# Causal attention with far global keys: only near and diagonal key blocks in the main loop, global keys and queries in tiles of their own

### Which function is being tuned?

```python
local_ok = (rel <= 0) & (rel >= -(lw - 1))            # rel = key - query, lw = 128
key_global = (k_idx % gs == 0)[None, :]               # gs = 64
query_is_global = (q_idx % gs == 0)[:, None]
allowed = (local_ok | key_global | query_is_global) & (rel <= 0)
scores = jnp.where(allowed, scores, jnp.float32(-1000000000.0))
w = jax.nn.softmax(scores, axis=-1)
out = jnp.einsum('bhtk,bhkd->bhtd', w, v)
```

### What was edited?

The main loop of the first attention now takes only the diagonal block and the block before it: key columns per query block are 128, 256, 256, 256, and query columns per key block 256, 256, 256, 128. The global keys that lie further back, none to four for a query block, are appended as extra columns of the score rows, by a second short product. For their weights each unit makes one tile: 32 keys (every eighth of the first 256) of four heads down the partitions against the last 256 queries, masked, exponentiated on ScalarE and multiplied with their own values. Queries at multiples of 64 are worked out apart: once a sequence, one tile of 16 heads x 8 queries against all 512 keys, softmax included, and its result replaces those columns of the output.

```diff
-MASKS = [("diag8", 8), ("reach", T), ("reached", T), ("window", P + WINDOW), ("windowed", P + WINDOW)] + [
+MASKS = [("diag8", 8), ("reach", 2 * P + 4), ("reached", 2 * P), ("far_keys", 2 * P), ("all_keys", T), ("window", P + WINDOW), ("windowed", P + WINDOW)] + [
...
-    allowed["reach"] = np.concatenate([allowed[n] & (q >= 0) & (k >= 0) for n in ("far", "far", "near", "causal")], 1)
-    allowed["reached"] = np.concatenate([(allowed[n] & (q >= 0) & (k >= 0)).T for n in ("causal", "near", "far", "far")], 1)
+    allowed["reach"] = np.concatenate([allowed["near"], allowed["causal"], q + k[:, :4] >= 0], 1)
+    allowed["reached"] = np.concatenate([allowed["causal"].T, allowed["near"].T], 1)
+    key, ahead = 8 * (q % 32), np.arange(2 * P)[None, :]
+    allowed["far_keys"] = (key % 64 == 0) & (key < np.where(ahead < P, P, 2 * P))
+    allowed["all_keys"] = np.arange(T)[None, :] <= 64 * (q % 8)
...
-        def swapped_phase(tag, oT, proj, s_mask, t_mask, prev, rope=False):
+        def swapped_phase(tag, oT, proj, s_mask, t_mask, prev, rope=False, far=False):
 
             NU, LAG = NB * HP, 2
             s_cols = [min(prev, t * P) + P for t in QUARTERS]
+            n_far = [2 * (t - 1) if far and t > 1 else 0 for t in QUARTERS]
             t_cols = [min(P + prev, T - j * P) for j in QUARTERS]
...
+                if far:
+                    w, m = divmod(k - 8 - LAG, 8)
+                    if 0 <= w < NU and m in (3, 5):
+                        found.append(("keys" if m == 3 else "keys_values", w))
+                    for name, lag in (("gs", 9), ("exp", 10), ("gt", 13), ("ga", 16), ("sum", 20), ("go", 52)):
+                        b, m = divmod(k - lag, 8 * HP)
+                        if 0 <= b < NB and m == 0:
+                            found.append((name, b))
...
+                    vg, vk = pair("vg", HP, DH + 1), pair("vk", 32)
+                    etk = pair("etk", 2 * P)
+                    gq, gmax, ge, gt = (sb(tag + n, [P, w], F32, c) for n, w in (("gq", P), ("gmax", 1), ("ge", T), ("gt", T)))
+                    ga, gden, gown, gpick = (sb(tag + n, [P, w], F32, c) for n, w in (("ga", H * (DH + 1)), ("gden", 1), ("gown", P), ("gpick", 8)))
...
-                                    pe.matmul(s_bank(("s", k, n))[:, 0:w], identb[:, :], M(s_mask)[:, P + prev - w:P + prev], start=True, stop=False,
+                                    pe.matmul(s_bank(("s", k, n))[:, 0:w + more], identb[:, :], M(s_mask)[:, P + prev - w:P + prev + more], start=True, stop=False,
                                               skip_group_check=True)
...
-                                    pe.matmul(s_ps[S_AT["s", k, n] % 3][:, 0:w], a[u % 2][rows(h), q * P:(q + 1) * P],
-                                              kT[u // HP % 2][rows(h), (q + 1) * P - w:(q + 1) * P], start=False, stop=True,
-                                              skip_group_check=True).then_inc(s_full, 1)
+                                    mm = pe.matmul(s_ps[S_AT["s", k, n] % 3][:, 0:w], a[u % 2][rows(h), q * P:(q + 1) * P],
+                                                   kT[u // HP % 2][rows(h), (q + 1) * P - w:(q + 1) * P], start=False, stop=True,
+                                                   skip_group_check=True)
+                                    if n_far[q]:
+                                        mm = pe.matmul(s_ps[S_AT["s", k, n] % 3][:, w:w + n_far[q]], a[u % 2][rows(h), q * P:(q + 1) * P],
+                                                       kT[u // HP % 2][rows(h), 0:n_far[q] * 64:64], start=False, stop=True, skip_group_check=True)
+                                    mm.then_inc(s_full, 1)
...
+                        def far_keys(u):
+                            o_ps = t_bank(("keys", u))
+                            pe.matmul(o_ps[:, 0:2 * P], identb[:, :], M("far_keys"), start=True, stop=False, skip_group_check=True)
+                            for h in range(HP):
+                                mm = pe.matmul(o_ps[rows(h), 0:2 * P], kx[u % 2][rows(h), 0:2 * P:8], up[u % 2][rows(h), 2 * P:T],
+                                               start=False, stop=True, skip_group_check=True)
+                            mm.then_inc(t_full, 1)
+                        def far_values(u):
+                            pe.wait_ge(v_ready, u + 1)
+                            pe.wait_ge(t_taken, T_AT["keys", u] + 1)
+                            for h in range(HP):
+                                pe.matmul(att[u % HP // 2][rows(h), 2 * P:T], vk[u % 2][rows(h), :], etk[u % 2][rows(h), :], start=False, stop=False,
+                                          skip_group_check=True)
+                        def all_keys(name, b):
+                            if name == "gs":
+                                o_ps = s_bank((name, b))
+                                pe.wait_ge(gq_ready, b + 1)
+                                pe.matmul(o_ps[:, :], gq[:, :], kT[b % 2][:, :], start=True, stop=False)
+                                pe.matmul(o_ps[:, :], identb[:, :], M("all_keys"), start=False, stop=True).then_inc(s_full, 1)
+                            elif name == "gt":
+                                o_ps = t_bank((name, b))
+                                pe.wait_ge(exp_done, b + 1)
+                                for j in QUARTERS:
+                                    mm = pe.transpose(o_ps[:, j * P:(j + 1) * P], ge[:, j * P:(j + 1) * P], ident)
+                                mm.then_inc(t_full, 1)
+                            elif name == "ga":
+                                o_ps = t_bank((name, b))
+                                pe.wait_ge(t_taken, T_AT["gt", b] + 1)
+                                for j in QUARTERS:
+                                    mm = pe.matmul(o_ps[:, 0:H * (DH + 1)], gt[:, j * P:(j + 1) * P], v[b % 2][:, j, :, :, :].rearrange("p h r w -> p (h r w)"),
+                                                   start=(j == 0), stop=(j == NT - 1))
+                                mm.then_inc(t_full, 1)
+                            else:
+                                o_ps = s_bank((name, b))
+                                pe.wait_ge(own_ready, 2 * b + 2)
+                                pe.matmul(o_ps[:, 0:8], gown[:, :], gpick[:, :], start=True, stop=True).then_inc(s_full, 1)
...
+                            if n == "vg":
+                                o_ps = t_bank(("vg", b))
+                                for h in range(HP):
+                                    mm = pe.matmul(o_ps[rows(h), 0:32], xb[:, 0:2 * P:8], proj["v"][:, rows(h)], start=True, stop=True)
+                                mm.then_inc(t_full, 1)
...
-                                dve.tensor_reduce(nmax[u % 2][:, q, at:at + 1], src[:, 0:s_cols[q]], AX.X, ALU.max, negate=True).then_inc(s_taken, 1)
+                                dve.tensor_reduce(nmax[u % 2][:, q, at:at + 1], src[:, 0:s_cols[q] + n_far[q]], AX.X, ALU.max, negate=True).then_inc(s_taken, 1)
...
+                        def all_keys(name, b):
+                            if name == "gs":
+                                src = full(("gs", b))
+                                if b > 0:
+                                    dve.wait_ge(exp_done, b)
+                                    dve.wait_ge(t_full, T_AT["gt", b - 1] + 1)
+                                dve.tensor_reduce(gmax[:, :], src[:, :], AX.X, ALU.max, negate=True).then_inc(top_found, 1)
+                                dve.wait_ge(top_found, b + 1)
+                                dve.tensor_scalar(ge[:, :], src[:, :], gmax[:, 0:1], None, ALU.add).then_inc(s_taken, 1)
+                            elif name == "sum":
+                                dve.wait_ge(t_taken, T_AT["ga", b] + 1)
+                                if b > 0:
+                                    dve.wait_ge(own_ready, 2 * b)
+                                dve.reciprocal(gden[:, :], ga[:, DH:DH + 1]).then_inc(gsum_ready, 1)
+                            else:
+                                src = full(("go", b))
+                                dve.wait_ge(s_taken, S_AT["num", b] + 1)
+                                dve.tensor_copy(oT[:, b * T:(b + 1) * T:64], src[:, 0:8]).then_inc(s_taken, 1)
...
+                                    src = full(("keys", n))
+                                    if n >= 2:
+                                        act.wait_ge(av_step, NT * (n - 1))
+                                    act.activation(etk[n % 2][:, :], src[:, 0:2 * P], ACT.Exp).then_inc(t_taken, 1)
+                                elif name == "exp":
+                                    act.wait_ge(s_taken, S_AT["gs", n] + 1)
+                                    act.activation(ge[:, :], ge[:, :], ACT.Exp).then_inc(exp_done, 1)
+                                elif name == "gt":
+                                    src = full(("gt", n))
+                                    if n > 0:
```

(97 more changed lines are left out.)

### What does the profiler show before the change?

How to read it: one execution, slowest core, us unless ns; L and a number is a source line. 1 busy time by engine, 2 the same in 40 slices (tenths; PEclk the granted TensorE clock), 3 DMA queues, 4 the chain that set the end, 5 groups by cost and what they waited for, 6 DMA issues and landing times. The chain is left out here.

```text
span 5037.9 us, 65548 instructions
## 1 busy us (share of the span) xinstructions
PE 4151.8 (82%) x20362; PEld 2144.7 (43%) x20424; DVE 3450.4 (68%) x9769; ACT 2032.0 (40%) x4211; POOL 1657.0 (33%) x1582
## 2 busy tenths in 40 slices
PE   7999967699988677877887887874599969998699
PEld 2333322255555235555565565552233323332344
DVE  3545543445533469999999999985598968999311
ACT  1333332233312334444444444442366646664333
POOL 1111100023200014444444444430377747776000
PEclk9999976699955777887787887876799989999799
DMA  1000000000000000000000000000122212221000
GB/s 81 1 1 1 1 1 0 0 2 2 2 1 0 5 0 1 1 1 1 1 1 1 1 1 1 1 1 0 38 68 67 68 39 70 68 66 56 0 6 11
DMA packets 42611, 84.04 MB, mean 17 GB/s; under 512 B 4560, under 2 KB 8656, under 8 KB 42064
## 3 DMA queue, kind: packets, MB, share of 16 engines
q1 hardware_dynamic: 42032, 73.68, 4.7%
q10 hardware_dynamic: 288, 6.73, 0.3%
HBM read 77.77 MB, written 2.62 MB: 16 GB/s over the span
## 5 line engine op out<-in xcount | busy, mean ns | idle before, releaser
L841 PE MATMUL bank<-a2kT,a2qx 128*128 128x32 f32 (+37 forms) x1024 | 509.4, 650 | 292.4 <-ACT a2ex L991 292.4
L968 DVE MATCH_REPLACE8 a2rest<-a2top,a2rest 128x40 f32<-128x40 f32 (+49 forms) x1440 | 600.1, 425 | 0.0
L1112 POOL TENSOR_TENSOR a2ex<-a2ex,a2rest 128x512 f32<-128x512 f32 (+5 forms) x264 | 321.8, 1247 | 798.2 <-ACT a2rest L1002 798.2
L964 DVE MAX8 a2top<-a2rest 128x8 f32<-128x40 f32 (+49 forms) x1440 | 520.1, 425 | 0.0
L865 PE MATMUL bank<-a2v,a2et 128*128 128x129 f32 (+10 forms) x2560 | 416.9, 297 | 25.8 <-ACT a2et L1013 25.6
L610 DVE TENSOR_REDUCE a0nmax<-bank 128x1 f32<-128x256 f32 (+3 forms) x512 | 231.3, 487 | 289.8 <-PE bank L528 289.2
L841 PEld LDWEIGHTS bank<-a2kT,a2qx 128*128 128x128 f32 x1024 | 242.7, 294 | 425.2 <-issue 285.1
L1013 ACT ACTIVATE a2et<-bank 128x512 f32<-128x512 f32 (+2 forms) x344 | 186.3, 566 | 528.2 <-PE bank L858 528.2
L865 PEld LDWEIGHTS bank<-a2v,a2et 128*128 128x128 f32 (+10 forms) x2560 | 336.7, 192 | 102.0 <-ACT a2et L1013 48.2
L680 ACT ACTIVATE a0et<-bank 128x256 f32<-128x256 f32 (+3 forms) x512 | 196.0, 434 | 406.6 <-PE bank L534 406.6
L1800 POOL TENSOR_TENSOR mbbu<-mbdtu,mbbs 128x1024 f32<-128x1024 f32 x128 | 299.5, 2353 | 125.7 <-DVE mbhs L1836 101.8
(11 more groups left out here) (465 smaller groups left out, 8525.8 us busy)
## 6 DMA issues: line engine op xcount, KB each, us to landing
mfbs<-mfb_rows SPq DMA_DIRECT2D x128, 256.0 KB, 3.2
mbbs<-mbb_rows SPq DMA_DIRECT2D x128, 256.0 KB, 3.3
wts<-w_dram ACTq DMA_DIRECT2D x1, 5995.0 KB, 19.7
xT<-xT_dram SPq DMA_DIRECT2D x1, 2048.0 KB, 25.5
out_dram<-t8xn SPq DMA_DIRECT2D x8, 256.0 KB, 2.3
cst<-consts_dram SPq DMA_DIRECT2D x1, 986.0 KB, 19.6
mask<-masks_dram SPq DMA_DIRECT2D x1, 804.0 KB, 21.1
f_wi<-ints_dram ACTq DMA_DIRECT2D x1, 576.0 KB, 4.6
```

Source lines behind the costliest of these rows:

```text
L841: pe.matmul(s_ps[k][:, at:at + w], qx[X % 2][:, n, :, :].rearrange("p h q -> p (h q)"), kT[X // NG % 2][:, 0:w], start=True, stop=False, s ...
L964: dve.max(top[p][:, r, n, :], tile_of(rest[p], k, at, i)).then_inc(found, 1)
L968: dve.match_replace(left, top[p][:, r, n, :], left, TAKEN).then_inc(replaced if r < ROUNDS - 1 else taken, 1)
L1112: pool.tensor_tensor(ex[X % 2][:, at], ex[X % 2][:, at], rest[X % 2][:, at], ALU.subtract).then_inc(kept, 1)
```

### What were the times without the change?

| | |
|---|---|
| median of 3 runs | 5047.94 us |
| profiled execution | 5039.65 us, span 5037.9 us |
| TensorE busy (matmuls) | 4151.8 us, 82% |
| VectorE busy | 3450.4 us, 68% |
| ScalarE busy | 2032.0 us, 40% |
| GpSimd busy | 1657.0 us, 33% |

### Did it help?

Change in run time: -1.4%.

The kernel took 4975.34 us (median; 4971.56 to 4981.25) against 5047.16 us before, a ratio of 0.9856 with a 95% interval of 0.984 to 0.9871: 71.8 us faster, where 18 us had been forecast. The profiled execution has a span of 4974.6 us, 63.3 us less than before; the profiled execution of before was itself 7.5 us shorter than its median.

A forecast was written before the change was run, and what follows sets the result against it. TensorE was taken to bound the first attention. Units falling by 1.9 us save 60 us over 32, global queries add 42 us over eight sequences: 18 us less, 5030 us, range 4980 to 5072.

The forecast's parts named there:

- TensorE sets the pace in the first attention: First attention before the change: TensorE busy 75.84 of 80 us at full granted clock, VectorE 40.50, ScalarE 28.19.
- A step costs its wider side, and the narrowing takes 3.9 us off a unit of eight steps: First attention's main loop: score products save 2.1 us, masks 1.3 us, value products 0.6 us less waiting; 3.9 us a unit.
- The work added inside the loop costs 2.0 us a unit: Per unit on TensorE: far-key tile 0.8 us, about half in a wait; its value products 0.6 us; short products 0.9 us.
- The global queries cost 5.3 us a sequence, with the delay of the maxima: Once a sequence: TensorE's products about 4 us, later maxima on VectorE about 1.3 us; 42 us over eight.
- The strongest way to the other side, short products that hold up their row group by 0.6 us a step: Short far products reload weights, 0.6 us a step instead of 0.22: 49 us more, 5079 us; slower by over 0.2%: 0.29.
- All sequences were counted alike: Whole first attention: 1.9 us off each of 32 units, 60 us; 5.3 us added to each of eight sequences, 42 us.

### Why was the prediction wrong?

The direction was right, the size was not: 18 us was forecast, 71.8 us came, and the time lay below the stated range of 4980 to 5072 us. In the traces the first attention, the one layer that was changed, ends 67 us sooner. **The main cause of the gain is the narrower score products, masks and value products: with them alone, and none of the work that was added for the far keys and the global queries, the kernel took 4925.36 us, and a unit of eight steps (four heads of one sequence) took 13.54 us instead of 17.36 us.** The work that was added gave back only part of that: the kernel with all of it takes 14.60 us a unit and 4975.34 us.

Point by point:

- *TensorE sets the pace in the first attention.* Right. It is busy 78.28 of 80 us in the changed kernel. The next stage starts at 606.2 us instead of 673.5 us, 67.3 us sooner, and the rest of the program lasts 4 us longer in the trace.
- *A step costs its wider side, and the narrowing takes 3.9 us off a unit of eight steps.* Right in size: 3.82 us with the narrowing alone. The Trainium skill, in "TensorE: Matmul & The Clock Gate", Part 3 on packing small matmuls, says that products on different row groups run at the same time; this trace agrees, with a score row's product and a score column's, on other row groups, both starting at 319.25 us and both shown as 0.48 us long.
- *The work added inside the loop costs 2.0 us a unit.* This was the first step that failed: it costs 1.06 us (14.60 us with it, 13.54 us without). The far-key tile was priced at about 1.0 us with its value products, waits taken off; with the tile left out a unit takes 0.57 us less. Its mask and four products fill 0.89 us, but a step with them is only 0.3 us longer, since TensorE had been waiting there for VectorE's maxima, 0.34 us in front of the second mask, and with the tile both masks go in behind one another. The short second products were priced at 0.22 us a step, by the part of an instruction's shown duration that doesn't depend on its columns; with them left out a unit takes 0.50 us less, 0.12 us a step. That part of the duration is not a price, because the durations overlap: a score product's first instruction is shown from 319.25 us for 0.48 us, and the second instructions of the same products start from 319.57 us on.
- *The global queries cost 5.3 us a sequence, with the delay of the maxima.* This was the second: the edge of a sequence, which is what it takes beyond four units of the middle, rises from 7.5 to 10.6 us, by 3.1 us. With the tile of the global queries left out a sequence is 2.3 us shorter. TensorE's products were priced at about 4 us, and with the small projection they are shown as about 4.0 us in a sequence, so their size was right; VectorE's maximum and subtraction, priced at 1.3 us, are shown as 0.69 and 0.75 us. But the whole costs less than the products alone are long, so part of them overlaps or falls into waits; which part no run separates. The narrowing alone leaves the edge at 7.4 us.
- *The strongest way to the other side, short products that hold up their row group by 0.6 us a step.* It did not come: 0.12 us.
- *All sequences were counted alike.* The sequences in the middle, from one first maximum to the next, are alike to 0.1 us, and each gained 7.96 us. The stage gained 67.3 us, 3.6 us more than eight times that: the first sequence and the drain of the last one differ. The first sequence gained 9.5 us, 1.5 us more than a later one, and here the clock may have a part. These are the busy times and the granted clock (the third value from the end) from 57 to 67 us, before and then after:

```profile
57.00:67.00 10.00, 9.42 (x36) 2.47 (x36) 3.34 (x6) 2.16 (x4) 3.50 (x4) 0.61 0.00 0
```

```profile
57.00:67.00 10.00, 9.45 (x105) 5.05 (x103) 4.74 (x12) 4.79 (x13) 0.08 (x1) 0.98 0.00 0
```

From 57 to 67 us the mean granted clock was 0.61 before and 0.98 after: TensorE, at half clock (0.50, 1.2 GHz) in the windows from 42 us on, had full clock back at about 57 us instead of 65 us. With the narrowing alone it came back at about 75 us, and the first sequence took 5.1 us longer than a later one, where with the whole change it took 2.1 us less. Whether the change itself brings the clock back sooner is open.

The account: units (17.36 - 14.60) x 32 = 88 us, edges -3.1 x 8 = -25 us, start and end +4 us, together 67 us, where 60 - 42 = 18 us had been forecast. Of the 49 us between them, 30 are overpriced additions in the units, 18 overpriced edges, 4 the start and the end, and the narrowing itself is 3 us the other way.

### What carries over to other kernels?

When work is added to an engine that sets the pace but still waits a little in every step, look up in the timeline what it waits for at the very place where the new work goes: the price can be well below the length of the work. Here 0.89 us of products, put where TensorE waited 0.34 us, made the step 0.3 us longer. Price a short matrix product by how much later the next group starts, not by the duration of one. Take what a narrowing saves from the wider of the products that run side by side, and read the length of a repeated stretch between neighbours in the middle of the stage: a mean that takes in the first and the last one mixes in the start, the drain and the clock there.

### What did the runs show of the hardware that was not expected?

- A second product of two or four columns on a row group that has just been used, with the same weights loaded again, puts off the following products by 0.12 us (a unit with four such steps took 14.60 us, and 14.10 us without them), though its instructions are shown as 0.2 us each.
- Eight products on 32x32 tiles (four heads, two instructions each) of 256 columns span 0.67 us, about as long as the eight value products on 128 rows, 0.64 us.
- At the start of the stage the clock stays at half (1.2 GHz) for different lengths: over the window from 57 to 67 us the mean granted clock was 0.98 after, 0.88 without the short products, 1.00 without the far-key tile, 0.59 without the global-query tile and 0.50 with the narrowing alone, with TensorE busy for 9.39 to 9.65 us of the ten in each. In the ten microseconds ahead of them it was busy for 8.98 to 9.79 us.
